# Attention steps in another order: two groups of transposes first, two projections with their side jobs last, and other PSUM banks for odd transposes and side jobs

### What does this kernel compute?

```python
proj = x @ W_in.T + b_in                  # q, k, v of 16 heads x 64
q, k, v = ...                             # each b, head, t, 64
q = _rope(q, sin, cos); k = _rope(k, sin, cos)
att = einsum('bhqd,bhkd->bhqk', q, k) * scale
att = where(tril, att, -inf)
att = softmax(att)
y = einsum('bhqk,bhkd->bhqd', att, v)
return y.reshape(b, t, H * VD) @ W_out.T + b_out
```

### What does the change do?

Within a step TensorE's order was: even transposes, scores of two units, weighed values of two units, projection, side job, odd transposes, projection, side job. It becomes: transposes of the odd unit left from the step before, then of the even one; scores; weighed values; projection, side job, projection, side job. Odd units are now transposed into the scores' banks, and the two scores tensors change roles from step to step (`score_bank`). Side jobs write into the banks of `turned_p` (`job_bank`), and so overlap the heads and the even transposes. The two projections alternate between `qk_p` and `side_p`. ScalarE copies both units' transposes at the start of a step.

```diff
+        job_p = [turned_p[:, 0:512], turned_p[:, 512:1024]]
...
-        def projection_bank(row, n):
-
-            return turned_p[:, 0:512] if first_row(row) and n % 2 else qk_p[:, :]
+        def projection_bank(n):
+            return side_p if n % 2 else qk_p
...
-            return qk_p if is_last(row) and t == 1 else side_p
-
-        def wait_side_free(pe, b, place):
-
-            n, at = place, b
-            while True:
-                n -= 1
-                if n < 0:
-                    n, at = n + PAIRS, at + -1
-                job = SIDE_JOB[n]
-                if job and side_row(job, at).exists():
-                    row = side_row(job, at)
-                    if job[0] == "v":
-                        return wait(pe, v_copied, row.count(4, int(job[1]) + 1))
-                    if job[0] == "o":
-                        return wait(pe, out_step, row.count(6, int(job[3]) + 1))
-                    return wait(pe, x_copied, row.count(1, 1))
-                if at.static and at.number() < -3:
-                    return
+            return (side_p, qk_p)[t] if is_last(row) else job_p[0]
...
+        def job_bank(job):
+            return job_p[SIDE_JOB.index(job) % 2]
+
+        def score_bank(u):
+
+            return scores[(u // 2 + 1 - u % 2) % 2]
+
+        def turned_bank(u):
+
+            if u % 2:
+                return scores[u // 2 % 2][:, :, 0:KEYS]
+            return turned_p[:, 0:2 * KEYS].rearrange("p (h k) -> p h k", h=2)
+
+        def wait_job_done(pe, b, place):
+
+            b, place = b + place // PAIRS, place % PAIRS
+            job = SIDE_JOB[place]
+            if job and side_row(job, b).exists():
+                row = side_row(job, b)
+                if job[0] == "v":
+                    wait(pe, v_copied, row.count(4, int(job[1]) + 1))
+                elif job[0] == "o":
+                    wait(pe, out_step, row.count(6, int(job[3]) + 1))
+                else:
+                    wait(pe, x_copied, row.count(1, 1))
...
             def copy_turned(row, u):
 
                 act.wait_ge(probsT_ready, row.count(PAIRS, u + 1))
                 wait(act, heads_ready, row.count(PAIRS, u - 1))
-                act.activation(probs_T[u % 2][:, :], turned_p[:, 0:2 * KEYS], ACT.Copy).then_inc(probsT_copied, 1)
+                act.activation(probs_T[u % 2][:, :].rearrange("p (h k) -> p h k", h=2), turned_bank(u), ACT.Copy).then_inc(probsT_copied, 1)
...
                 for s in range(STEPS):
-                    if b.exists():
-                        copy_turned(b, 2 * s)
+                    for back in (-1, 0):
+                        row, n = unit(b, 2 * s, back)
+                        if row.exists():
+                            copy_turned(row, n)
...
                     empty_side(2 * s)
-                    if b.exists():
-                        copy_turned(b, 2 * s + 1)
                     if ahead.exists():
                         exponentials(ahead, u + 1, 1)
                     empty_side(2 * s + 1)
...
                     if s == 0 and old.exists():
                         finish_end(old)
+                    if s in (1, 2) and prev.exists():
+                        add_bias(prev, s - 1)
                     if s == 1 and new.exists():
                         normalise_end(new)
-                    if s in (1, 2) and prev.exists():
-                        add_bias(prev, s - 1)
                     if s == 3 and prev.exists():
...
             def project_qk(row, n):
 
                 j, side = divmod(n, 2)
-                bank = projection_bank(row, n)
-                wait(pe, turned, row.count(8, n - 1 if first_row(row) else n))
+                bank = projection_bank(n)
+                wait(pe, turned, row.count(8, n - 1))
...
             def score(row, u):
 
-                wait(pe, exp_done, row.count(PAIRS, u - 1))
                 if u % 2 == 0:
+                    wait(pe, exp_done, row.count(PAIRS, u))
                     pe.wait_ge(rotated, row.count(8, u + 2))
+                else:
+                    wait(pe, probsT_copied, row.count(PAIRS, u - 3))
...
             def turn_probs(row, u):
 
                 pe.wait_ge(weighed, row.count(PAIRS, u + 1))
-                wait(pe, probsT_copied, row.count(PAIRS, u))
-                wait(pe, heads_done, row.count(PAIRS, u - 1 + u % 2))
+                if u % 2 == 0:
+                    wait(pe, heads_done, row.count(PAIRS, u - 1))
+                elif u + 1 < PAIRS or (row + 1).exists():
+                    wait(pe, exp_done, row.count(PAIRS, u + 2))
                 for h in range(2):
                     for to, of in ((0, 256), (128, 0), (256, 128)):
-                        last = pe.transpose(turned_p[:, h * KEYS + to:h * KEYS + to + 128], probs[u % 4][:, h, of:of + 128], ident[:, :])
+                        last = pe.transpose(turned_bank(u)[:, h, to:to + 128], probs[u % 4][:, h, of:of + 128], ident[:, :])
...
-                        wait_side_free(pe, b, place)
+                        heads, m = unit(b, place, -1)
+                        if heads.exists():
+                            wait(pe, heads_done, heads.count(PAIRS, m + 1))
+                        if not b.exists():
+                            wait_job_done(pe, b, place - 2)
                         side_job(job, side_row(job, b))
 
                 for s in range(STEPS):
+                    before, m = unit(b, 2 * s, -1)
+                    if before.exists():
+                        turn_probs(before, m)
                     if b.exists():
+                        wait_job_done(pe, b, 2 * s - 2)
+                        wait_job_done(pe, b, 2 * s - 1)
                         turn_probs(b, 2 * s)
                     ahead, u = unit(b, 2 * s, 2)
                     if ahead.exists():
                         score(ahead, u)
                         score(ahead, u + 1)
-
-                    before, m = unit(b, 2 * s, -1)
-                    ending = is_last(b) and s == STEPS - 1
-                    if ending:
-                        wait(pe, out_step, b.count(6, -4))
+                    if is_last(b) and s == STEPS - 1:
+                        pe.wait_ge(turned, b.count(8, 8))
                         out_product(b, 0, range(0, 5))
+                    if is_last(before) and not b.exists():
+                        for t in range(TILES):
+                            out_product(before, t, range(5, PAIRS - 1))
+
                     if b.exists():
                         pe.wait_ge(probsT_copied, b.count(PAIRS, 2 * s + 1))
                     elif before.exists():
                         pe.wait_ge(probsT_copied, before.count(PAIRS, m + 1))
                     if before.exists():
                         weigh_values(before, m)
-                    if s == 0 and is_last(before) and not b.exists():
+                    if is_last(before) and not b.exists():
                         for t in range(TILES):
                             out_product(before, t, range(PAIRS - 1, PAIRS)).then_inc(out_ready, 1)
                     if b.exists():
                         weigh_values(b, 2 * s)
+                    if is_last(b) and s == STEPS - 1:
+                        out_product(b, 1, range(0, 5))
                     if s == 0 and b.static and b.number() == -1:
                         pe.wait_ge(w_lo, 1)
                     if nxt.exists():
...
                     side(2 * s)
-                    if ending:
-                        pe.wait_ge(turned, b.count(8, 8))
-                        out_product(b, 1, range(0, 5))
-                    if b.exists():
-                        turn_probs(b, 2 * s + 1)
-                    if ending:
-                        for t in range(TILES):
-                            out_product(b, t, range(5, PAIRS - 1))
                     if s == 0 and b.static and b.number() == -1:
                         pe.wait_ge(w_lo, 2)
                     if nxt.exists():
...
```

More of the change, by code:

```diff
@@ L204, in unit @@
             return b + (u + ahead) // PAIRS, (u + ahead) % PAIRS
-        def first_row(row):
-            return row.static and row.number() == 0
-        def projection_bank(row, n):
-            return turned_p[:, 0:512] if first_row(row) and n % 2 else qk_p[:, :]
+        def projection_bank(n):
+            return side_p if n % 2 else qk_p
         def side_row(job, b):
@@ L383, in copy_values @@
                 wait(act, heads_ready, (row + -2).count(PAIRS, PAIRS))
-                act.activation(v_sb[row.parity][:, t, half * 512:half * 512 + 512], side_p[:, :],
+                act.activation(v_sb[row.parity][:, t, half * 512:half * 512 + 512], job_bank(job)[:, :],
                                ACT.Copy).then_inc(v_copied, 1)
@@ L403, in exponentials @@
                 for t, at, keys in BLOCKS:
-                    last = act.activation(probs[u % 4][:, h, at:at + keys], scores[u % 2][:, h, at:at + keys], ACT.Exp, scale=-1.0,
```

(23 more changed lines are left out.)

### What did one profiled run look like?

The page is one execution under the profiler, slowest core; times in us unless marked ns, Lnnn a source line. Parts: engine busy times, 40 slices in busy tenths (PEclk is TensorE's granted clock), DMA queues, the critical chain, the costliest instruction groups (busy, mean ns, idle before and its releaser), DMA issues. The chain is left out here.

```text
span 1718.9 us, 46503 instructions
## 1 busy us (share of the span) xinstructions
PE 1611.3 (94%) x14562; PEld 1366.2 (79%) x14578; DVE 1424.5 (83%) x4913; ACT 1203.3 (70%) x3451; POOL 938.3 (55%) x1241
## 2 busy tenths in 40 slices
PE   6999999999999999999999994799999999999997
PEld 5788888888888888888888872688888888888886
DVE  6788888888888888888888866788888888888884
ACT  4788787887887887878878872456666665665652
POOL 4777777777777777767677762232233333223222
PEclk9999999999999999999999997899999999999998
DMA  4433333233333333333332321000110000000000
GB/s 136 114 107 83 80 80 81 75 83 80 76 84 77 79 82 78 80 80 77 83 80 74 82 52 31 14 1 22 26 30 18 18 18 18 18 18 18 24 22 13
DMA packets 104526, 99.33 MB, mean 58 GB/s; under 512 B 20689, under 2 KB 70610, under 8 KB 104146
## 3 DMA queue, kind: packets, MB, share of 16 engines
q1 hardware_dynamic: 103970, 97.38, 22.0%
q10 hardware_dynamic: 432, 0.60, 0.1%
HBM read 22.41 MB, written 8.39 MB: 18 GB/s over the span
## 5 line engine op out<-in xcount | busy, mean ns | idle before, releaser
L404 ACT ACTIVATE probs<-scores,neg_max 128x256 f32<-128x256 f32 (+1 forms) x1024 | 422.9, 429 | 66.9 <-DVE neg_max L520 64.1
L509 DVE SCALAR_TENSOR_TENSOR turned_ab<-qk_p,bqk_sb,turn_sb 128x512 f32<-128x512 f32 x504 | 354.5, 745 | 78.9 <-PE qk_p L624 78.5
L520 DVE CUSTOM_DVE_ANT_0 scores<-scores,mask_sb 128x256 f32<-128x256 f32 (+1 forms) x1024 | 328.7, 395 | 47.7 <-PE scores L666 47.4
L314 POOL TENSOR_TENSOR qk<-turned_ab,swapped_b 128x512 f32<-128x512 f32 x256 | 328.9, 1285 | 18.0 <-DMA swapped_b<-turned_ab 17.9
L328 POOL TENSOR_TENSOR probs<-probs,inv 128x256 f32<-128x256 f32 x256 | 157.2, 614 | 270.4 <-DVE inv L528 267.7
L391 ACT ACTIVATE probs_T<-turned_p 128x768 f32<-128x768 f32 x256 | 208.9, 816 | 92.6 <-PE turned_p L677 88.6
L1303 PEld LDWEIGHTS down<-w_sb,mid 128*128 128x128 f32 x2048 | 246.9, 192 | 30.3 <-DVE acc L1146 14.6
L1303 PE MATMUL down<-w_sb,mid 128*128 128x128 f32 x2048 | 252.8, 277 | 8.9 <-DVE acc L1146 6.4
L624 PE MATMUL qk_p<-x_hl,w_hl 128*128 128x256 f32 x1512 | 245.3, 298 | 14.9 <-DVE turned_ab L509 8.9
L331 POOL TENSOR_SCALAR probs<-probs,inv 128x256 f32<-128x256 f32 x512 | 238.8, 479 | 0.0
L624 PEld LDWEIGHTS qk_p<-x_hl,w_hl 128*128 128x128 f32 x1512 | 195.0, 189 | 52.4 <-DVE turned_ab L509 26.8
(11 more groups left out here) (131 smaller groups left out, 2546.1 us busy)
## 6 DMA issues: line engine op xcount, KB each, us to landing
swapped_b<-turned_ab SPq DMA_DIRECT2D x1024, 64.0 KB, 2.0
x_in<-in_x SPq DMA_DIRECT2D x32, 128.0 KB, 2.1
x_res<-in_x SPq DMA_DIRECT2D x32, 128.0 KB, 2.3
x<-x_new SPq DMA_DIRECT2D x32, 128.0 KB, 1.9
xb<-x SPq DMA_DIRECT2D x16, 256.0 KB, 2.8
xr<-x SPq DMA_DIRECT2D x16, 256.0 KB, 3.0
out<-fin SPq DMA_DIRECT2D x64, 64.0 KB, 1.7
w_sb<-in_w SPq DMA_DIRECT2D x2, 1024.0 KB, 5.2
```

The lines of the kernel that those rows point to most:

```text
L314: pool.tensor_tensor(qk[row.parity][:, side, 2 * j:2 * j + 2, :], turned_ab[n % 4][:, 0, :, :], swapped_b[n % 4][:, :, :], ALU.add).then_i ...
L404: last = act.activation(probs[u % 4][:, h, at:at + keys], scores[u % 2][:, h, at:at + keys], ACT.Exp, scale=-1.0, bias=neg_max[u % 4][:, t ...
L509: last = dve.scalar_tensor_tensor(out=turned_ab[n % 4][:, :, c, :], in0=part, scalar=bqk_sb[:, col:col + 1], in1=turn_sb[:, side, :, :], o ...
L520: last = dve.tensor_tensor_reduce(s, s, mask_sb[:, COLS - keys:COLS], -1.0, 3.0e38, ALU.add, ALU.min, neg_max[u % 4][:, t, h:h + 1])
```

### What were the times without the change?

| | us |
|---|---|
| median of three executions | 1721.78 (1720.69 to 1723.9) |
| profiled execution, own time | 1720.74 |
| profiled execution, span | 1718.9 |
| TensorE matmul busy, 60 to 1020 us of the span | 941.95 of 960 |
| VectorE, ScalarE, GpSimd busy, same stretch | 824.59, 775.43, 693.10 |
| TensorE's granted clock, same stretch | 1.00 of full speed |
| side job out0 starts (timeline of TensorE) | at 514.84 |
| transposes after the side job v3 start (same timeline) | at 510.32 |

### What was predicted before the run?

TensorE, busy 942 of 960 us, was taken to set the attention stage's pace. Terms -1.2 + 0.75 + 0.6 = +0.15 us a row, times 31 rows about +4 us, gave 1725 us, range 1704 to 1744.

### What happened to the run time?

Change in run time: +0.84%.

| | before | after |
|---|---|---|
| median, us | 1721.24 (1719.31 to 1723.9, 4 executions) | 1736.05 (1732.7 to 1737.46, 4 executions) |
| profiled execution, own time / span, us | 1720.74 / 1718.9 | 1732.7 / 1730.9 |
| first and last weighing of values in TensorE's trace, us | 33.5 and 1036.2 | 33.1 and 1050.6 |
| TensorE's granted clock, 60 to 1020 us of the span | 1.00 | 1.00 |

The ratio is 1.0084, 95% interval 1.007 to 1.0099: the change makes the kernel 14.8 us slower. In the traces the attention part alone is longer by 14.8 us ((1050.6 - 33.1) - (1036.2 - 33.5)). All of the loss is there: the spans differ by 12.0 us only, as in the trace after what follows the attention part took 2.4 us less, and what leads up to it 0.4. TensorE's clock is the same in both stretches and explains nothing.

What follows compares the result with a forecast made beforehand.

Steps and rivals of the forecast that it cites:

- The two mechanisms: TensorE in the attention stage: old waits go, 1.2 us a row; new waits for copied banks come, 0.75 and 0.6 us.
- The old waits, 1.2 us a row: TensorE: 0.4 us twice a row behind the single projection bank and 0.4 once behind uncopied transposes go.
- Head wait, 0.6 us: First side job waits for the odd unit's copied head, 0.6 us once a row, as VectorE came late to the maxima.
- The slack near zero in other steps: In the other steps the first side job's wait for the head has slack near zero and may cost 0.1 us.
- Waits for copied side jobs, 0.75 us in three steps: Even unit's transposes wait for the previous step's side job to be copied, 0.2 to 0.3 us in three of four steps.
- The step that failed: Even unit's transposes were taken as due 0.57 us after 510.32; the sum had no term for slower succession.
- The strongest other side, 1706 us: Transposes following no faster than 0.75 us hide the side-job wait, VectorE catches up, row loses 0.5 us; faster overall had chance 0.35.

### Why the kernel became slower, and where the prediction was off

The forecast was slightly slower, 1725 us, from a difference of near equal terms: 1.2 us a row of old waits removed, 1.35 us of new waits made. The kernel took 1736.05 us against 1721.24, 0.54 us a row more and not 0.15. The two mechanisms were right; the size was less than a third of what came. The direction came out as forecast, but with a sum so near to zero that was in part luck: the forecast itself called its sign open and gave slower a chance of 0.41.

**Main cause.** TensorE got two new waits that cost 1.5 us a row, more than the 1.2 us of the ones it lost. The first: the side job after the first projection now shares a bank with the odd unit's head, and waits until ScalarE has copied it. In the step with out0, the first half of the output product of the row before, the distance from projection to out0 rose from 0.81 to 1.45 us, 0.64 us once a row. The copy is late because VectorE, kept by the two layernorms, takes the maxima 1.65 us after the scores begin. It was as late in the kernel before (1.62 us), where nothing waited for the copy so early. With VectorE's normalisation of the attention output cut to one column of 128, which leaves part of the result out, the maxima, the head copy and out0 all came 0.5 us earlier and the time fell by 15.2 us, to 1720.82; the same cut in the kernel before gave nothing (1722.04 against 1722.29). The second: the even unit's transposes share banks with the side jobs of the step before and wait until these are copied. Their distance to the transposes ahead of them is 0.87 us in the mean after a value side job and 0.91 us after the transposes of the input, against 0.65 where nothing is awaited, 0.70 us a row with the two steps of the first kind, and 0.86 with what is lost behind them. With both side jobs placed between the projections, so that the second projection covers the copy, the time fell by 12.6 us to 1723.42. With both measures together it was 1710.79 us, 0.9937 of the kernel before (0.992 to 0.9953), while the kernel before gained nothing from the cut: with most of the two waits gone the new order needs less of TensorE's time, and in the changed kernel the waits ate that and more.

**The old waits, 1.2 us a row: right.** The prediction had 0.4 us go twice behind the single projection bank and 0.4 us once behind a transpose not yet copied. The distances of 0.97 us from transposes to a projection and of 1.19 us from a projection to transposes are gone: projections follow each other across a side job with no wait.

**Head wait, 0.6 us: right** (0.64 measured), with its reason. The slack near zero in other steps came as forecast too: in every other row the first side job of the second value step starts 0.91 us after its projection in place of 0.83, about 0.04 us a row. That the first value side job of a step takes 0.80 us until the next group, where the second takes 0.70, is no wait: the projection behind it is shorter by as much (0.71 against 0.83).

**Waits for copied side jobs, 0.75 us in three steps: near.** Measured are 0.22, 0.22 and 0.26 us between the transposes, and 0.05 to 0.06 more each until the scores, 0.86 in all.

**The step that failed is the term left out of the sum.** The prediction let the second group of transposes follow the first after 0.57 us, the distance from transposes to a projection before. Two groups in a row are 0.65 apart even with no wait, and the scores follow 0.75 later: 1.40 us for the pair where nothing is awaited. The kernel before paid 0.57 + 0.78 in the two steps with an output product and, its wait taken off, 0.57 + 0.75 in the two with values. That is 0.05 and 0.08 us a step, 0.26 a row, between 7 and 8 us. With it the terms give -1.2 + 0.64 + 0.86 + 0.26 = +0.56 us, and 0.54 was measured. Smaller differences nearly cancel: an output product is followed 0.03 us later, twice a row, and the group pairs of projection and value side job take 0.10 more a row (the 0.04 above is in it), while the input transposes are followed 0.18 us sooner. Why two groups of transposes in a row are further apart was not tried.

**The strongest other side, 1706 us,** rested on the wait for the copied side job being hidden behind slower transposes and on VectorE catching up. Neither came: the copy is waited for with the transposes 0.65 us apart, and VectorE starts the maxima of the step with out0 1.65 us after the scores, 1.62 before. That the second projection is ready earlier did not help, since VectorE is still at the layernorm of the output (515.50 to 517.5) when it could take it.

**A missed expectation.** Moving out0 behind both projections was to give 20 us and gave 5 (1731.42 us): the head wait went, but the even transposes stood 1.17 us behind the others until VectorE had read out0's product. That run also had VectorE normalise the input first, for 1.67 us, and the product was read 0.68 us after out0's end, in place of 0.11. So most of the new wait, by an estimate some 15 us of time, is owed to VectorE's order; a run with out0 moved and that order kept was not made. A side job has a reader of its bank ahead of it and one behind it, and both have to be looked at when it moves.

The Trainium skill, "PSUM — Partial Sum Buffer", section "PSUM bank collisions raise a hardware error", says that two engines must be kept apart by semaphores for each bank and group of 32 partitions, whichever columns they touch. So giving out0 the unused columns at the end of a shared bank would not have freed it from the head's copy, and this was not tried. No run here shows such a collision; what the runs show is the price of keeping the engines apart, a wait of 0.64 us where the reader of the bank is late.

Still open: 0.1 us in the distance of the transposes when both side jobs run before the second projection (0.76 against 0.65), and how low the order would go with every wait gone.

### What carries over to other kernels?

When banks are regrouped, list for each group on the busiest engine which reader it now waits for, and compare the moment it wants the bank with the moment the reader is done in every step of the period, the worst one above all: here three steps had slack near zero and the one with the late engine cost 0.64 us. Take the distance between starts, not the recorded idle time, as the price of a wait: the waits of 0.22 us before the even transposes stand in no line of TensorE's list of waits. A wait for a copy can be covered by putting another group of the same engine between the writer of a bank and its next user (12.6 us here). When a group moves, look at the readers' order too: one normalisation put ahead of a read held the next group back by about 0.5 us a row. And a cut of work that helps the new order and not the old one shows which wait is to blame.

### What did the runs show that was not expected?

- Two groups of six 128x128 transposes in a row start 0.65 us apart; a projection follows such a group after 0.57 us.
- VectorE was busy 786 us of 960 after the change and 825 before, and the kernel was slower. Its idle time before the maxima rose from 47.7 to 98.3 us by the pages. Most of the fall is one pair of instructions a row, the normalisation of the input, which took 1.68 us before and 0.71 after in the rows shown, and 47.6 and 21.8 us in all between 60 and 1020 us; most of the rest is that this stretch holds fewer rows of the input after. The fall goes with VectorE's order: where the changed kernel was run with the normalisation ahead of out0's bias again, it took 1.67 us. GpSimd's addition of rotated halves ran from 516.94 to 518.22 us beside most of the slow one and from 523.75 to 525.03 beside half of the fast one. That this is the reason was not tried. The first row below is of the kernel before, the second of the changed one.

```profile
516.63 1.68 DVE L496 TENSOR_SCALAR x_norm<-x_in,mv_in,rstd_in 128x128 f32<-128x128 f32 x2
```

```profile
524.66 0.71 DVE L502 TENSOR_SCALAR x_norm<-x_in,mv_in,rstd_in 128x128 f32<-128x128 f32 x2
```

- Taking a normalisation down to one column of 128 cut VectorE's lateness by 0.53 us only: the pair fell from 1.57 to 0.45 us, but the addition behind it took 1.02 us in place of 0.42 in the changed kernel, and 1.05 us in the kernel before with the same cut (below). Why is open.

```profile
509.24 0.45 DVE L551 TENSOR_SCALAR att<-att,mv_out,rstd_out 128x1 f32<-128x1 f32 x2
509.72 1.05 DVE L557 TENSOR_TENSOR x_new<-att,x_res 128x256 f32<-128x256 f32 x1
```
